# A two-layer spectral convolution: the middle between the transforms is rebuilt

**Profile.** The page is one execution under the profiler, slowest core; times in us unless marked ns, Lnnn a source line. Parts: engine busy times, 40 slices in busy tenths (PEclk is TensorE's granted clock), DMA queues, the critical chain, the costliest instruction groups (busy, mean ns, idle before and its releaser), DMA issues.

```text
span 1195.3 us, 23710 instructions
## 1 busy us (share of the span) xinstructions
PE 997.6 (83%) x9050; PEld 581.2 (49%) x9050; DVE 736.6 (62%) x1289; ACT 294.5 (25%) x592; POOL 9.5 (1%) x6
## 2 busy tenths in 40 slices
PE   5799999999995969998999987788778777887770
PEld 1144444443353959998555544444444444444340
DVE  2988989899893054452777765465555644654460
ACT  1244434344352024442121211112111011111000
POOL 0000000000000010000000000000000000000000
PEclk9999999999996969997898988878879768778875
DMA  9999999999947035550599999999999999999997
GB/s 383 403 383 403 383 376 418 386 396 416 381 205 158 3 104 162 167 163 1 207 401 424 423 427 427 426 427 424 423 418 377 427 405 399 427 409 403 424 411 320
DMA packets 89669, 410.07 MB, mean 343 GB/s; under 512 B 7200, under 2 KB 42144, under 8 KB 42400
## 3 DMA queue, kind: packets, MB, share of 16 engines
q1 hardware_dynamic: 89632, 409.54, 85.6%
HBM read 275.29 MB, written 134.22 MB: 343 GB/s over the span
## 4 chain that ended last, share of the span: by engine, by line
DMA 52%; PE 24%; DVE 14%; SPq 5%; issue 2%; ACT 0%; DVEq 0%
DMA out<-ring 34%; DMA ring<-in_x 16%; DVE arena L808 11%; PE banks L539 6%; PE banks L598 4%; SPq L295 3%; PE banks L522 3%; PE banks L493 3%; PE banks L584 2%; PE banks L370 2%; DMA arena<-in_L_conv_w_imag 2%; SPq L337 2%; DVE ring L994 1%; PE banks L386 1%; PE banks L528 1%
## 5 line engine op out<-in xcount | busy, mean ns | idle before, releaser
L994 DVE TENSOR_TENSOR ring<-ring,banks 128x512 f32<-128x512 f32 x512 | 321.6, 683 | 261.3 <-DMA ring<-in_x 147.0
L598 PE MATMUL banks<-z,back 64*128 64x512 f32 x1024 | 354.7, 750 | 104.4 <-DVE ring L994 93.3
L808 DVE BATCH_NORM_STATS2 arena<-ring 128x6 f32<-128x512 f32 x512 | 305.3, 679 | 45.5 <-DMA ring<-in_x 45.5
L370 PE MATMUL banks<-ring,early 128*34 128x512 f32 x1024 | 243.6, 603 | 28.5 <-DMA ring<-in_x 28.4
L598 PEld LDWEIGHTS banks<-z,back 64*128 64x128 f32 x1024 | 139.9, 220 | 185.7 <-DVE ring L994 135.6
L584 PEld LDWEIGHTS banks<-back,qs 64*34 64x34 f32 x4096 | 133.2, 118 | 109.1 <-issue 108.2
L766 ACT COPY z<-banks 128x512 f32<-128x512 f32 x128 | 75.0, 586 | 435.6 <-PE banks L584 435.6
L584 PE MATMUL banks<-back,qs 64*34 64x64 f32 x4096 | 153.3, 231 | 0.6 <-ACT qs L758 0.6
L370 PEld LDWEIGHTS banks<-ring,early 128*34 128x34 f32 x1024 | 64.7, 112 | 152.4 <-issue 106.3
L641 ACT COPY arena<-banks 98x512 f32<-98x512 f32 x128 | 73.7, 589 | 149.6 <-PE banks L370 149.6
L539 PE MATMUL banks<-arena 128*64 128x64 f32 (+3 forms) x1088 | 70.1, 223 | 0.0
(11 more groups left out here) (92 smaller groups left out, 369.2 us busy)
## 6 DMA issues: line engine op xcount, KB each, us to landing
ring<-in_x SPq DMA_DIRECT2D x240, 1024.0 KB, 15.3
out<-ring SPq DMA_DIRECT2D x128, 1024.0 KB, 20.6
arena<-in_L_conv_kernel_re SPq DMA_DIRECT2D x34, 256.0 KB, 2.9
arena<-in_L_conv_kernel_im SPq DMA_DIRECT2D x34, 256.0 KB, 3.2
arena<-in_L_conv_w_real SPq DMA_DIRECT2D x1, 2304.0 KB, 15.5
arena<-in_L_conv_w_imag SPq DMA_DIRECT2D x1, 2304.0 KB, 25.9
early<-in_early_c SPq DMA_DIRECT2D x1, 710.0 KB, 11.8
back<-in_back_c SPq DMA_DIRECT2D x1, 256.0 KB, 24.5
```

The source lines that it names most:

```text
L370: last = nc.tensor.matmul(banks[half * HALF:half * HALF + HB, t % 4], row_basis[:, ht], xs[:, t // 2, ht, half, (t % 2) * WT:(t % 2 + 1) * ...
L598: nc.tensor.matmul(banks[:, 4 + t % 4, :], inverse_basis("rows", half, ht * P, P), zv[half * HALF:half * HALF + KROWS, j % 2, w_at:w_at + ...
L808: last = nc.vector.bn_stats(bnv[:, hf, g, :], xpos[:, hf, g])
L994: v.tensor_tensor(dst, dst, banks[:, 4 + t % 4, :].rearrange("p (w c) -> p w c", c=C), ALU.add).then_inc(added, 1)
```

**Timings so far.**

- median of three runs: 1190.96 us (1188.41 to 1195.2)
- profiled execution, its own time: 1197.16 us
- its span: 1195.3 us
- TensorE busy: 997.6 us (83%)
- VectorE busy: 736.6 us (62%)
- ScalarE busy: 294.5 us (25%)
- DMA, forward and inverse stage: about 380 and 416 GB/s
- DMA, 425 to 575 us: 2 to 168 GB/s

**Computes.**

```python
# layer 0: 12 x 12 frequencies of the full FFT
x_ft = jnp.fft.fft2(xc, axes=(-2, -1))[:, :, :12, :12]
out_ft = jnp.einsum('bcmn,comn->bomn', x_ft, w)          # w: 64 x 64 x 12 x 12, complex
x = x + real(ifft2(out_ft padded with zeros))
# layer 1: 16 + 16 rows of 17 frequencies of the real FFT
Yf[:, :16, :17] = jnp.einsum('xyij,bxyj->bxyi', kernel[:16, :17], Xf[:, :16, :17])
Yf[:, -16:, :17] = jnp.einsum('xyij,bxyj->bxyi', kernel[-16:, :17], Xf[:, -16:, :17])
x = x + irfftn(Yf)
# before each layer: _gn(x), mean and variance over the image and pairs of channels
```

**Patch.** The weights of layer 0 are loaded in four pieces and copied by GpSimd and VectorE into an order in which the 64 weights of one frequency lie together; its 144 products run in six chunks of 24, and placement and statistics follow chunk by chunk. In layer 1 a chunk is a pair of rows of frequencies (m and 32-m), 16 chunks in all. The operands are exchanged: the spectra of the 8 images in four variants (64 columns for two frequencies) are the stationary operand, which GpSimd builds, and the turned weights are the moving one, 128 columns at a time. The products of both rows add up in PSUM and give the basis of the inverse transform directly; it is written to a scratch tensor in HBM and read back, image by image. The sums on VectorE and the transposes and copies that built that basis on the chip for each image (lines 568, 758, 970 to 986) are gone. The column products of the inverse stage read it as it comes, with a stride of 64 elements between neighbouring weights (before: none).

```diff
...
-        qs = sb("qs", C * HB, at=xm_at)
+        q0 = sb("q0", C * HB, at=xm_at)
...
+        q_scratch = nc.dram_tensor("q_scratch", (VAR, B, NR, MR, C), F32).ap()
...
-        qsv = qs[:, :].rearrange("nb (o k) -> nb o k", k=HB)
+        q0v = q0[:, :].rearrange("nb (k o) -> nb k o", o=C)
...
+        def frequencies(c):
+            return (0, MR - 1) if c == 0 else (c, 2 * (MR - 1) - c)
...
+            for i in range(W0_PIECES):
+                if i == 0:
+                    sp.wait_ge(turned, B * GROUPS)
+                    sp.wait_ge(cols_done, B * COLUMN_PIECES)
+                elif i >= 2:
+                    sp.wait_ge(packed_pool, 2 * (i - 1))
+                for rows, w in ((slice(0, C), w_dram[0]), (slice(C, P), w_dram[1])):
+                    sp.dma_start(w0_rawv[rows, i % 2], w[i]).then_inc(w0_loaded[i], 16)
...
+            def write_q(c):
+                sp.wait_ge(q_out, c + 1)
+                for m, k, tile in (((0, 0, 0), (MR - 1, 1, 1)) if c == 0 else ((c, q_buffer(c)[0], q_buffer(c)[0]),)):
+                    for i in range(4):
+                        src = qov[k][32 * i:32 * i + 32, 0:KK * 2 * C].rearrange("p (kk n o) -> p kk n o", kk=KK, n=2)
+                        dst = q_write[:, i:NR - 1:4, m]
+                        sp.dma_start(dst, src[:, :, i % 2]
+                                     ).then_inc(q_written[k], 16)
+                    sp.dma_start(q_write[:, NR - 1, m], qov[k][tile * HALF:tile * HALF + VAR * B, KK * 2 * C:]
+                                 ).then_inc(q_written[k], 16)
+
+            def load_q(b):
+                for q in range(2):
+                    for r in range(2):
+                        sp.dma_start(q0[q * NR:(q + 1) * NR, r * MR * C:(r + 1) * MR * C],
+                                     q_read[2 * q + r, bass.ds(b, 1)].rearrange("b n mo -> (b n) mo")).then_inc(q_loaded, 16)
...
+                    if again and s == SLOTS // 2 + 1:
+                        sp.wait_ge(z_done, (k + 1) * PIECES * ZGROUPS)
+                        load_q(k)
...
+            def y0_chunk(t):
+                pe.wait_ge(x0_stored, (YC * (t + 1) - 1) // 48 + 1)
+                if t >= 2:
+                    pe.wait_ge(y0_stored, t - 1)
+                for f in reversed(range(YC)):
+                    a = max(0, f - WIDE + 1)
+                    last = nc.tensor.matmul(banks[0:C, 4 + t % 2, a * 2 * B:(f + 1) * 2 * B], w0v[:, t * YC + f],
+                                            xs0f[:, t * YC + a:t * YC + f + 1], start=True, stop=True)
...
+            def turn_kernels(c):
+                if c < 2:
...
+                    for i, t in enumerate(ts):
+                        last = nc.tensor.transpose(banks[:, bank, i * P:(i + 1) * P], raw2v[:, t].rearrange("p ri j -> p (ri j)"),
...
-                for f in reversed(range(CHUNK)):
-                    a = max(0, f - WIDE + 1)
-                    last = nc.tensor.matmul(banks[0:C, 6 + i, a * 2 * B:(f + 1) * 2 * B], ktv[:, i, f],
-                                            xstv[:, i, a:f + 1], start=True, stop=True)
...
+            def mix(c):
+                pe.wait_ge(kt_act, (c + 1) * len(ACT_GROUPS))
+                pe.wait_ge(kt_dve, (c + 1) * len(DVE_GROUPS))
+                pe.wait_ge(s_built, c + 1)
+                if c:
+                    pe.wait_ge(q_out, max(1, c - 1))
+
+                def product(x, tile, n, modes, bank, at, start, stop):
+                    return nc.tensor.matmul(banks[tile * HALF:tile * HALF + modes * VAR * B, bank, at:at + modes * C],
+                                            sscol[:, c % 2, x, n * VAR * B:(n + modes) * VAR * B],
+                                            ktv[c % 2][:, x, n * C:(n + modes) * C], start=start, stop=stop)
+
+                k = q_buffer(c)[0]
+                for kk in range(KK):
+                    for x in range(2):
+                        for tile in range(2):
+                            product(x, tile, 4 * kk + 2 * tile, 2, 4 + (k if c else x), kk * 2 * C,
+                                    x == 0 or c == 0, x == 1 or c == 0)
+                for x in range(2):
+                    last = product(x, k if c else x, NR - 1, 1, 6, 0, x == 0 or c == 0, x == 1 or c == 0)
                 last.then_inc(mixed, 1)
...
+            for c in range(CHUNKS):
+                mix(c)
+                if c + 2 < CHUNKS:
+                    turn_kernels(c + 2)
...
-                    pe.wait_ge(q_stored, k * QGROUPS + QGROUPS)
+                    pe.wait_ge(q_loaded, k * 64 + 64)
...
-                            qsv[0:KROWS, zg * ZG + c, :], inverse_basis("cols", 0, half * WH + j * PW, PW),
+                            q0v[0:KROWS, :, zg * ZG + c], inverse_basis("cols", 0, half * WH + j * PW, PW),
...
-                    elif j + 1 == PIECES and more and i % 2 == 1 and i // 2 < QGROUPS:
-                        may_turn_basis(k + 1, i // 2)
-                        rows_tile(k, t, first)
-                        turn_basis(k + 1, i // 2)
...
+            def pack_w0(i, f0, f1):
+                pool.wait_ge(w0_loaded[i], 32)
+                o = C // W0_PIECES
+                nc.gpsimd.tensor_copy(w0v[:, f0:f1, i * o:(i + 1) * o],
+                                      w0_rawv[:, i % 2, :, f0:f1].rearrange("p o f -> p f o")).then_inc(packed_pool, 1)
...
+            def store_kernels(c):
+                for g in ACT_GROUPS:
+                    ts = TGROUPS[g]
+                    act.wait_ge(kt_done, c * len(TGROUPS) + g + 1)
+                    if c >= 2:
+                        act.wait_ge(mixed, c - 1)
+                    nc.scalar.copy(ktt[c % 2][:, :, :, ts[0]:ts[-1] + 1],
+                                   banks[:, (TBANKS_FIRST if c == 0 else TBANKS)[g], 0:len(ts) * P
+                                         ].rearrange("p (t x q) -> p x q t", x=2, q=HALF)).then_inc(kt_act, 1)
...
+            def regroup(c):
+                act.wait_ge(k_loaded[c % 2], (c // 2 + 1) * 32)
+                act.wait_ge(kt_done, c * len(TGROUPS))
+                nc.scalar.copy(raw2v[:, :, 0], rawv[:, c % 2, 0]).then_inc(regrouped_act, 1)
...
+            xw = xm[:, :].rearrange("p (x n v b) -> p x n v b", n=NR, v=1, b=B)
+            for c in range(CHUNKS):
+                j, first, second = c // 2, *swapped_at(c)[1:]
+                pool.wait_ge(swapped[j % 2], (j // 2 + 1) * 64)
+                if c >= 2:
+                    pool.wait_ge(mixed, c - 1)
+                for x, at in enumerate((first, second)):
+                    turned_x = xswv[:, j % 2, x, at:at + NR * B].rearrange("p (n v b) -> p n v b", v=1, b=B)
+                    for fam, src, to in ((0, xw[:, frequencies(c)[x]], ssv[:, c % 2, x, :, 0::3]),
+                                         (1, turned_x, ssv[:, c % 2, x, :, 1:3])):
+                        factor = tabv[:, fam, :, x].rearrange("p (n v) b -> p n v b", n=1)
+                        last = nc.gpsimd.tensor_tensor(to, src.broadcast_to([P, NR, 2, B]),
+                                                       factor.broadcast_to([P, NR, 2, B]), ALU.mult)
+                last.then_inc(s_built, 1)
...
+            def store_mixed(c):
+                dve.wait_ge(mixed, c + 1)
+                w = KK * 2 * C
+                split = YKK * 2 * C
+                for m, k, tile in (((0, 0, 0), (MR - 1, 1, 1)) if c == 0 else ((c, q_buffer(c)[0], q_buffer(c)[0]),)):
+                    if q_buffer(c)[1]:
+                        dve.wait_ge(q_written[k], q_buffer(c)[1] * Q_DMAS * 16)
+                    if m < M0:
+                        base = y0tv[:, m].rearrange("p (k n) o -> p k n o", n=1).broadcast_to([P, YKK, 2, C])
+                        four = [t.rearrange("p (k n o) -> p k n o", n=2, o=C)
+                                for t in (qov[k][:, 0:split], banks[:, 4 + k, 0:split])]
+                        v.tensor_tensor(four[0], four[1], base, ALU.add)
+                        v.tensor_copy(qov[k][:, split:w], banks[:, 4 + k, split:w])
+                    else:
+                        v.tensor_copy(qov[k][:, 0:w], banks[:, 4 + k, 0:w])
+                    rows = slice(tile * HALF, tile * HALF + VAR * B)
+                    last = v.tensor_copy(qov[k][rows, w:w + C], banks[rows, 6, 0:C])
+                last.then_inc(q_out, 1)
...
-            def bases(k, b):
-
...
```

More of the change, by code:

```diff
@@ L48 @@
 BANK = 512
-CHUNK = 16
-CHUNKS = MODES // CHUNK
-KG = CHUNK // 4
+CHUNKS = MR - 1
+ROWS = NR
+XW = NR * C
+VAR = 4
+TGROUPS = [range(a, min(a + 4, ROWS)) for a in range(0, ROWS, 4)]
+TBANKS_FIRST, TBANKS = (0, 1, 0, 1, 0), (0, 1, 2, 3, 7)
+ACT_GROUPS, DVE_GROUPS = (0, 1, 2), (3, 4)
+KK = 4
+Q_DMAS = 5
+YM = 2
+YC = YM * M0
+YCHUNKS = M0 // YM
+YKK = M0 // 4
+W0_PIECES = 4
 WIDE = 4
-QG = 8
-QGROUPS = -(-HB // QG)
 EXTRA = 3
@@ L98 @@
                           ("pair", P), ("pair_top", P), ("spread", P), ("ones", 1), ("eps", 1), ("minus_n_top", 1),
[L99 to L103, removed]
```

(208 more changed lines are left out.)

378 lines of the change are left out of this document (128 added, 250 removed).

**Effect.** The kernel now needs 32.3% more time.

The changed kernel takes 1575.64 us (median of four, 1573.85 to 1579.7) against 1191.69 us: ratio 1.323, 95% interval 1.318 to 1.327. It is slower by a third.

What follows compares the result with a forecast made beforehand. TensorE was taken to bound the middle and DMA the inverse stage; layer 0 -10, layer 1 -22, tail +5, inverse stage +3 gave about -24 us: 1167 us, range 1135 to 1203.

Steps and rivals of the forecast that it cites:

- DMA mostly idle in the middle: Between forward and inverse stages: DMA mostly idle, TensorE busy all the time, so the change is worth what it takes off there.
- a chunk of layer 1 (5.4 us): Layer 1: 17 transposes, 2.3 us, and 36 product instructions, 2.2 to 4 us; sixteen chunks of about 5.4 us.
- allowed 3 us: Inverse stage: the basis arrives behind queued image transfers; 3 us more.
- the 10 us forecast for layer 0: Layer 0: packed weights and overlap save about 17 us, loading in pieces and GpSimd packing return some 7: 10 us earlier.
- forecast were 86: Layer 1 as a whole: 86 us against 108, 22 us less.
- The product instruction itself: Layer 1: 36 product instructions of twice the columns per chunk, estimated at 60 to 110 ns each.
- forecast were 5 us more: Tail: the way through memory costs about what transposes and sums cost; strided first column instructions add 5 us.
- The first 256 column instructions: Tail: 13.9 us before the change, they pay for the stride; 5 us more.
- the 10 to 27 ns forecast: Inverse stage: the stride adds this to each of 512 column instructions per image, 5 to 14 us, less than TensorE's idle share.
- The strongest way to slower: Inverse stage: strided loads double the column instruction, TensorE, also waiting for the basis, binds; about 1215 us; slower overall 0.18.

**Why the prediction was wrong.**

Forecast was 1167 us, some 24 us faster; measured were 1575.6 us.

**The main cause is the weight load of layer 1, a transfer dealt to two of the 16 DMA engines.** The forecast summed what the engines compute for a chunk of layer 1 (5.4 us) and gave the transfers no term at all. That step failed. It had called DMA mostly idle in the middle, but the row that it named shows the DMA engines 0.56 busy at 164 GB/s in layer 1 of the kernel before. The changed load takes two rows of frequencies in one transfer, so its outermost dimension is 2. The trace shows two engines busy (DMA share 0.13) at 52 GB/s, 29 to 30 us for each pair of loads, and 22 us a chunk with TensorE idle for 15 of them. With each row in a transfer of its own, the same bytes and everything else unchanged, the kernel took 1348.3 us instead of 1575.6, a load 5.5 to 6.0 us where the chain of waits shows one, and the first store went from 803.5 to 570.8 us. That is 227 of the 384 us.

The Trainium skill, "DMA: Bandwidth & Descriptors", section "Why a DMA increments its semaphore by 16 and not by 1", says that a transfer gets the largest number of engines up to 16 that divides the outermost dimension of both its sides. The trace agrees for 2 (DMA share 0.13) and for 17 rows (0.06, at 26 GB/s, while the first read-back was alone under way).

**The second cause is the read-back of the basis in the inverse stage.** The forecast had seen that it arrives behind queued image transfers, and allowed 3 us; the stage took 155 us more. Here the mechanism was right and the size was off by far, for two reasons. The transfers have 17 rows and run on one engine; spread over 16, with the weight loads spread too, the kernel took 1272.6 us instead of 1348.3. And they were issued from the queue of the image transfers, while TensorE's program waits for the next image's basis ahead of the current image's remaining row products: each late read-back, 19 to 22 us even when spread, stops the image that needs none of it. Issued from ScalarE's queue as soon as the buffer is free, some 8 us earlier, with both loads spread, the wait vanished and the kernel (from here on the mended kernel) took 1189.7 us. How much of this is the other queue and how much the earlier issue was not separated. Spreading is needed with it: from ScalarE's queue on one engine, with the weight loads spread, the kernel took 1315.7 us.

**A wait costs twice.** With both loads spread and the old queue, TensorE's granted clock falls to 0.51 while it waits for the first read-back, and it stays at 0.50, the 1.2 GHz level, for the 31 us behind it. There 32 column instructions take 1.88 us and four row instructions 2.01 us; in the mended kernel, where TensorE was busy before and the granted clock is 1.00, a step of both takes 2.48 us. Eight such steps an image are about 11 us.

**What was right, or off in size.** The start of layer 1 differs by 10 us between two traces whose programs are the same up to there (440.0 us in the kernel before, 429.9 us with the strided column weights alone), so the 434.3 us of the mended kernel show no gain ahead of it. Counted from the end of the forward stage (the last small product of its statistics) it is 68 us against 71 and 67: the 10 us forecast for layer 0 are not seen. Layer 1 takes 99 us, from 434.3 to 533.2, against 107 to 108 in those two; forecast were 86. The product instruction itself is as forecast, 36 in 2.24 us or 62 ns, but TensorE still waits: 25 us in six waits for ScalarE, which waits 32 us for the weight loads, with the DMA engines now 0.78 busy at 178 GB/s. So even then the transfers that the forecast left out bind layer 1 in part. The tail, from the last product of layer 1 to the first store, takes 28 us against 29; forecast were 5 us more. In all the first store comes 8 to 12 us earlier, counted from the end of the forward stage, instead of 27. The first 256 column instructions, forecast to pay for the stride, take 13.89 us against 13.87. At the full clock 32 of them take 1.42 to 1.50 us against 1.09, 10 to 13 ns each, inside the 10 to 27 ns forecast, and TensorE has the slack: the stride alone on the kernel before gave a ratio of 1.0047. The inverse stage takes 626.4 us against 618.8 us before, and 625.1 us with the stride alone (one trace of each), so it gives most of the gain back: the mended kernel takes 1189.7 us against 1195.0 us of the kernel before, run beside it, 0.4% less.

The strongest way to slower that was named, TensorE bound by strided loads at 1215 us, is not what happened. It named the wait for the read-back beside them, and that part did.

**What to carry to other kernels.**

Before summing engines, give every new transfer a term of its own, and look at its outermost dimension on both sides: here 2 and 17 gave two DMA engines and one, at about 26 GB/s each, and a DMA share of 0.13 or 0.06 gave it away. A small transfer that something on the path waits for should not be issued behind large ones in the same queue, and should not sit on one engine while large ones are under way. Where an engine's program puts the next item's work ahead of the present item's, any lateness of the next item stops the present one.

**What the runs showed of the hardware.**

- The two faults are not additive: on the inverse stage, ScalarE's queue with its earlier issue was alone worth 32 us, the spreading alone 64 to 65 us, both 149 us.
- A queue of its own does not free a transfer that sits on one engine: issued from ScalarE's queue, 290 KB took 35 us while the image transfers ran at 416 to 430 GB/s, longer than the 26 us it took from the shared queue.
- Weights read with a stride of 256 bytes load in 177 ns instead of 118 ns for 34 columns, at 64 rows. At the low clock, 0.50 in the stretch of the first 256 column instructions, nothing of it is seen: 13.89 us with the stride and 13.87 without it.
